# A block with attention and 64 experts on one core: token and expert stages in one instruction block, and a shared expert of split operands

## The chip, the core and the metric

The kernel runs on one core of one Trainium2 chip. The metric is the device time in microseconds (us) of one execution. Three runs of the kernel before took 2020.49 to 2024.04 us, with a median of 2023.24 us. One more execution was profiled; all rows below are from it.

Five engines run their own instruction streams: PE (TensorE, matmuls and transposes), ACT (ScalarE), DVE (VectorE), POOL (GpSimd) and SP (SyncE, which here only issues DMAs). They meet through semaphores.

## The reference

The input is x of 4096 tokens by 256. After a modulated layer norm, an attention block with a memory network gives a merged output; then comes a second norm and a feed-forward part with a shared expert and 64 routed experts:

```
h   = layernorm(x) * (1 + ca) + sa
x   = x + ga * attention_and_memory(h)          # windowed attention, a memory MLP of 256-1024-256,
                                                # one gradient step on it, two sigmoid gates
h   = layernorm(x) * (1 + cb) + sb
x   = x + gb * ffn(h)

ffn(h): shared = swiglu(h, shared_w1, shared_w2)                 # 256 -> 2 x 768 -> 256
        gates  = softmax(h @ wg.T); w, idx = top_k(gates, 8); w = w / sum(w)
        rank   = place of each (token, choice) in its expert's list; valid = rank < 160
        buf    = zeros(64, 160, 256) with the valid rows of h    # rows over capacity are dropped
        out    = swiglu(buf, expert_w1, expert_w2) per expert
        ffn    = shared + sum of w * out over each token's valid choices
```

## The kernel before, in words

There are three stages, each in a block of its own that ends with a barrier of all engines and the clearing of its semaphores.

`memory_stage` (stage 1, to about 763 us) does the attention and the memory's gradients. The diff doesn't touch it.

`token_stage` (stage 2, to about 1307 us) goes through the tokens in 8 chunks of 512. For chunk c, `body(c)` on PE does the memory MLP's up projection (8 blocks `z`) and its down projection `om`, then two gates with `linT`, the merge, the residual, the second norm's input turned to `hT`, and the logits with `wgT`. The routing and the shared expert of a chunk run one body later: in `body(c)`, for c from 1, DVE makes the gates' weights (`route`), PE the ranks (`ranks`), DVE the slot numbers (`slots_of`, which writes `index`), and PE the shared expert: `shared_up` (12 blocks of 2 matmuls with `s1T` as weights and `hT`, 128x512 each) and `shared_down` (24 matmuls with `gT` as weights and `s2T`, 128x256 each). ACT does the silu of a block, DVE the product `gT`. The memory MLP already uses the split form: an operand is held as a high and a low part of the type fp32r, and `mm_split` (line 82) makes three matmuls of each. The shared expert uses plain f32 matmuls (line 1148). In ordinary text "chunk 1" to "chunk 8" are the routed chunks; chunk 8 is routed after the last body.

A routed chunk is sent to its experts by POOL: each row of `row` (the token's 256 values, 64 gate weights, and its number) is written to `slots` in memory at the places in `index`. That is 32 `DMA_INDIRECT` instructions a chunk: 8 choices by 4 groups of 128 tokens (`scatter_rows`, line 1785). `pace` lets POOL go on from one choice to the next only when PE has reached a given point of the chunk, so the 32 instructions come in groups. There are two buffers `row0`, `row1` and two of `index`, each with its semaphore `row_out0`, `row_out1`; loops of ACT, DVE and POOL therefore do two chunks in a pass. Chunk 7's 32 are sent without `pace`. Of chunk 8, three choices (`HELD = 3`, 12 instructions) are sent at the end of stage 2 and the other 20 at the start of stage 3, from `last_row`; the semaphores `level0` to `level7` count their landing. SP loads the first expert's weights and its rows at the end of stage 2.

`expert_stage` (stage 3, 1310 to 2021 us) runs the 64 experts. For expert n, PE turns the rows (`turn_x`, 4 transposes, line 1937), does `down(n - 1)` (24 matmuls 128x160), `up(n)` (24 matmuls) and `turn_y(n - 1)` (4 transposes, line 1972). ACT copies `xT` and `yT` and does the silu; DVE makes `gT` in two halves g = 0 and 1 (line 1900) and after them the weighted rows `y` of expert n - 1 (`y_rows`, line 1888, 2 instructions), of which there is one buffer; before it writes, DVE waits until the rows of expert n - 2 have been added. POOL then adds them to the output in memory with 2 `DMA_INDIRECT` (line 1918), each expert's after the one before has landed (`added`). SP loads an expert's rows and weights one or two experts ahead, and of the first eight experts waits for the `level`s of chunk 8.

```python
            def pace(c, k):
                at = (None, ("sh_mm", (c - 1) * 2 * FC + 9), ("sh_mm", c * 2 * FC), ("so_mm", 2 * c),
                      ("z_mm", (c + 1) * HC + 5), ("lin_mm", (c + 1) * 4 + 1), ("om_mm", (c + 1) * 2 + 1),
                      ("om_mm", (c + 1) * 2 + 2))[k]
```

## Time and profile before

| | before |
|---|---|
| median of 3 runs | 2023.24 us (2020.49 to 2024.04) |
| the profiled execution | 2023.3 us, span 2021.6 us |
| PE busy | 1947.8 us (96%) |
| DVE busy | 1002.4 us (50%) |
| POOL busy | 926.9 us (46%) |
| ACT busy | 792.2 us (39%) |
| stage 1, stage 2, stage 3 | 0 to 763, 763 to 1307, 1310 to 2021.6 us |

The span runs from the first to the last recorded instruction. The page cuts it into 40 slices of 50.5 us; its digits are tenths of busy time. In a timeline a row is: start in us, duration in us, engine, line of kernel.py, operation, what is written from what, shape; "x48" says that 48 such instructions in a row are shown as one, and a bracket at the end gives idle time just before it and what ended that wait. "early" is the name of the buffer that also holds `hidden`. Ends of matmuls are modelled, so two PE rows can overlap a little.

### The profile page before, as it was taken

The page shows a single profiled execution, that of the slowest core. Times are in us where ns is not written, and L with a number is a line of the kernel's source. Part 1 is how long each engine was busy: PE and PEld are TensorE (multiplying, and loading weights), DVE is VectorE, ACT ScalarE, POOL GpSimd, SP SyncE. Part 2 cuts the span into 40 slices and gives each one's busy share as a digit, 9 for nine tenths or more (in the row PEclk, how much of TensorE's full clock was granted, in tenths as well). Part 3 has the DMA queues.
Part 4 walks back from the last instruction along what each step waited for, and adds up shares of the span by engine and source line. Part 5 has one row for each costly group of instructions (what it writes and reads, how often), then busy time and mean ns, then how long its engine had stood idle before and what let it go on. Part 6 is the DMA issues. An engine that isn't in the chain of part 4 may idle for free. (4 is left out here: it accounts for less than half of the span.)

```text
span 2021.6 us, 34864 instructions
## 1 busy us (share of the span) xinstructions
PE 1947.8 (96%) x12000; PEld 1668.9 (83%) x12000; DVE 1002.4 (50%) x2202; ACT 792.2 (39%) x1601; POOL 926.9 (46%) x667
## 2 busy tenths in 40 slices
PE   7999999999999998999999996889999999999996
PEld 5888888888888886667666673579999999999996
DVE  7877777777777775456545663312221222212221
ACT  6666666666666654343323431111121111111111
POOL 5656666665665650255555557242222222222222
PEclk9999999999999999999999998889999999999998
DMA  6211111111011103021110110267778777777774
GB/s 212 66 36 35 34 34 47 35 37 34 32 34 34 48 19 121 19 63 42 43 42 1 42 32 1 64 203 242 254 261 270 261 262 250 258 265 242 257 257 133
DMA packets 103840, 233.75 MB, mean 116 GB/s; under 512 B 20629, under 2 KB 84716, under 8 KB 95345
## 3 DMA queue, kind: packets, MB, share of 16 engines
q1 hardware_dynamic: 79216, 220.48, 31.1%
q0 software_dynamic: 24576, 12.69, 4.1%
q8 instruction: 24, 0.39, 0.1%
q14 instruction: 24, 0.19, 0.0%
HBM read 194.56 MB, written 78.45 MB: 135 GB/s over the span
## 5 line engine op out<-in xcount | busy, mean ns | idle before, releaser
L1785 POOL DMA_INDIRECT slots<-b_row,b_index x224 | 244.4, 1091 | 247.0 <-issue 141.2
L1900 DVE TENSOR_TENSOR c_gT<-bank,c_sil 128x480 f32<-128x480 f32 x128 | 84.2, 658 | 531.3 <-PE bank L1808 502.5
L1918 POOL DMA_INDIRECT out_rows<-c_y,c_x x96 | 134.0, 1395 | 366.7 <-DVE c_y L1888 347.1
L1808 PE MATMUL bank<-c_gT,c_w 128*128 128x160 f32 x1536 | 223.6, 302 | 4.5 <-issue 4.5
L1808 PE MATMUL bank<-c_xT,c_w 128*128 128x160 f32 x1536 | 217.6, 301 | 5.4 <-issue 5.4
L1808 PEld LDWEIGHTS bank<-c_xT,c_w 128*128 128x128 f32 x1536 | 213.2, 192 | 6.5 <-issue 6.5
L1808 PE MATMUL bank<-c_xT,early 128*128 128x160 f32 x1536 | 216.7, 301 | 0.5 <-ACT c_xT L1868 0.5
L1808 PEld LDWEIGHTS bank<-c_gT,c_w 128*128 128x128 f32 x1536 | 212.1, 191 | 4.7 <-issue 4.7
L1808 PEld LDWEIGHTS bank<-c_xT,early 128*128 128x128 f32 x1536 | 213.0, 192 | 0.8 <-ACT c_xT L1868 0.8
L1875 ACT ACTIVATE c_sil<-bank 128x480 f32<-128x480 f32 x128 | 73.0, 570 | 251.2 <-PE bank L1808 245.9
L1148 PE MATMUL bank<-b_hT,b_s1T 128*128 128x512 f32 x384 | 166.4, 592 | 0.0
L1148 PEld LDWEIGHTS bank<-b_hT,b_s1T 128*128 128x128 f32 x384 | 72.8, 190 | 90.5 <-issue 90.4
L439 POOL TENSOR_TENSOR last_row<-last_row,a_e 128x256 f32<-128x256 f32 x33 | 54.4, 1649 | 130.8 <-DVE a_e L694 129.2
L1861 ACT COPY c_yT<-bank 128x160 f32<-128x160 f32 x128 | 31.1, 295 | 190.1 <-PE bank L1808 182.0
L1918 POOL DMA_INDIRECT out_rows<-c_y,mod x32 | 44.8, 1399 | 130.7 <-DVE c_y L1888 113.0
L1148 PE MATMUL bank<-b_s2T,b_gT 128*128 128x256 f32 x384 | 88.4, 392 | 14.8 <-DVE b_gT L1489 14.8
L420 POOL TENSOR_TENSOR a_prob<-a_prob,a_prec 128x1024 f32<-128x1024 f32 x33 | 62.5, 1894 | 86.9 <-DVE a_prec L741 86.9
L1148 PEld LDWEIGHTS bank<-b_s2T,b_gT 128*128 128x128 f32 x384 | 75.7, 198 | 29.1 <-DVE b_gT L1489 15.2
L534 ACT ACTIVATE a_prob<-a_logit,a_npeak 128x256 f32<-128x256 f32 x132 | 65.6, 498 | 58.8 <-DVE a_npeak L723 58.8
L1489 DVE TENSOR_TENSOR b_gT<-bank,early 128x512 f32<-128x512 f32 x48 | 33.0, 691 | 106.3 <-PE bank L1148 101.1
L1338 ACT ACTIVATE early<-bank,b1c 128x512 f32<-128x512 f32 x64 | 44.1, 689 | 103.6 <-PE bank L82 101.0
L427 POOL TENSOR_TENSOR last_row<-early 128x1024 f32<-128x1024 f32 x32 | 77.0, 2408 | 12.1 <-ACT early L543 12.1
(298 smaller groups left out, 4601.3 us busy)
## 6 DMA issues: line engine op xcount, KB each, us to landing
early<-in_e1T SPq DMA_DIRECT2D x32, 1536.0 KB
c_w<-in_e2T SPq DMA_DIRECT2D x64, 768.0 KB
c_w<-in_e1T SPq DMA_DIRECT2D x32, 1536.0 KB
slots<-a_fill SPq DMA_DIRECT2D x16, 642.0 KB, 3.9
c_x<-slots SPq DMA_DIRECT2D x48, 200.6 KB
a_x_in<-in_x SPq DMA_DIRECT2D x32, 128.0 KB, 2.1
xT_tiles<-a_xT SPq DMA_DIRECT2D x32, 128.0 KB, 1.7
swaT_tiles<-a_swaT SPq DMA_DIRECT2D x32, 128.0 KB, 1.7
```

What stands on the lines that cost most here:

```text
L420: pool.tensor_tensor(prob[:], prob[:], prec[:].unsqueeze(2).to_broadcast([P, HEADS, 2 * P]), ALU.mult).then_inc(S("prob"), 1)
L427: pool.tensor_tensor(h[:], zb[:], sg[:], ALU.mult).then_inc(S("h"), 1)
L439: pool.tensor_tensor(e_sum[:], e_sum[:], e[:], ALU.add).then_inc(S("e_sum"), 1)
L534: ins = act.activation(prob[:, s, :], logit[:, s, :], ACT.Exp, bias=npeak[:, s:s + 1], accum_out=psums[:, s:s + 1])
L1148: return nc.tensor.matmul(out, lhsT, rhs, start=first, stop=last, skip_group_check=True)
L1338: act.activation(hidden[:, j, :], bank((BANK_Z if after else BANK_FIRST)[j]), ACT.Silu, bias=b1c[:, j:j + 1])\
L1489: dve.tensor_tensor(gT[:, j, :], bank(banks[2 * j + 1]), sil[j % 2], ALU.mult).then_inc(S("gT"), 1)
L1785: pool.indirect_dma_start(out=T["slots"], out_offset=bass.IndirectOffsetOnAxis(ap=index[:, t, k:k + 1], axis=0), in_=row[:, t, :], in_offs ...
L1808: return nc.tensor.matmul(out, lhsT, rhs, start=first, stop=last, skip_group_check=True)
L1875: act.activation(flat(sil[:, g * H:(g + 1) * H, :]), psum[1 + 2 * g][:, 0:H * CAP], ACT.Silu)\
L1900: dve.tensor_tensor(flat(gT[p][:, g * H:(g + 1) * H, :]), psum[2 + 2 * g][:, 0:H * CAP], flat(sil[:, g * H:(g + 1) * H, :]), ALU.mult).the ...
L1918: pool.indirect_dma_start(out=T["out"], out_offset=bass.IndirectOffsetOnAxis(ap=token, axis=0), in_=y[:, h, :], in_offset=None, bounds_che ...
```

## The change

Five things are changed.

1. Stages 2 and 3 stand in one block: each engine goes from its part of `token_stage` straight to its part of `expert_stage`, without a barrier between them; semaphores of both are kept to the end. `B(...)` in the expert stage is a semaphore of the token stage.
2. The scatters are not paced: 32 `DMA_INDIRECT` stand in one run, and chunk 8's 32 too (`HELD` is gone). There is one buffer `row` and one `index`, so that all loops do one chunk in a pass, and ACT, DVE and POOL wait for all of a chunk's scatters to land (`row_out`) before they write these.
3. The shared expert's operands `hT`, `gT`, `s1T` and `s2T` are split, and its matmuls go through `mm_split`. ACT makes the high parts (`hT_high`, `gT_high`), DVE the low ones. `gT` now lies in `hidden`, and its parts in `h2`. The raw weights are loaded into buffers that are free then (`row`, `last_row`, `hT`, and `hidden`) and split in the first body.
4. In the expert stage there are two buffers `y`, the semaphore `y` counts each half, DVE makes `y` between the two halves of `gT`, and PE's `turn_y` stands between the two halves of `up`.
5. The first expert's weights and the rows of the first experts are loaded by SP at new points.

The diff, cut to its core, with changes of indentation alone and hunk headings left out:

```diff
-    s1T = sb("s1T", [P, DC, 2 * FFN])
-    s2T = sb("s2T", [P, FC, D])
-    gT = sb("gT", [P, FC, CH])
+    s1T = split("s1T", [P, DC, 2 * FFN])
+    s2T = split("s2T", [P, FC, D])
...
+    hTs = split("hT", [P, DC, CH])
...
-    index = [sb(f"index{p}", [P, TPC, TOPK], U32) for p in range(2)]
-    row = [sb(f"row{p}", [P, TPC, ROW]) for p in range(2)]
+    index = sb("index", [P, TPC, TOPK], U32)
+    row = sb("row", [P, TPC, ROW])
...
-    sil = [hidden[:, FC + p, :] for p in range(2)]
+    gT, sil, gTs = hidden, [hidden[:, FC + p, :] for p in range(2)], h2
     x2_last, hm_last = xT, swaT
+    s1_flat = [flat(t[:]) for t in s1T]
+    s1_raw, at = [], 0
+    for t in (row, buf["last_row"], hT):
+        n = min(math.prod(t.shape[1:]), DC * 2 * FFN - at)
+        s1_raw.append((slice(at, at + n), flat(t[:])[:, 0:n]))
+        at += n
+    s2_raw = hidden[:, 0:FC // 2, :].rearrange("p j n -> p (j n)")
...
+        for cols, raw in s1_raw:
+            sp.dma_start(raw, T["s1T"].rearrange("p k n -> p (k n)")[:, cols]).then_inc(S("s1_in"), 16)
...
+        sp.wait_ge(S("h2_low"), 4)
+        sp.dma_start(s2_raw, T["s2T"].rearrange("p k n -> p (k n)")).then_inc(S("s2_in"), 16)
...
-    @block.gpsimd
-    def _(pool):
+    def gpsimd(pool):
...
-        def tokens(c, row, p=None):
-            if p is not None and (not isinstance(c, int) or c > 2):
-                wait_apart(pool, S(f"row_out{p}"), sent(c, p), S("passed_pool"))
+        def tokens(c, row):
+            if not isinstance(c, int) or c > 1:
+                wait_apart(pool, S("row_out"), (c - 1) * LIST, S("passed_pool"))
...
-        def pace(c, k):
...
             wait_apart(pool, S("index"), c, S("passed_pool"))
-            for k in ks:
-                if step:
-                    step(c, k)
-                scatter_rows(pool, T, row, index, (k,), last_slot, done)
+            scatter_rows(pool, T, row, index, ks, last_slot, done)
...
-        pool.wait_ge(S("route_const"), 1)
-        def routed_chunk(c, p, step):
-            tokens(c, row[p], p)
...
-        with pool.Fori(3, LAST, 2) as c:
-            routed_chunk(c, 1, pace)
-            routed_chunk(c + 1, 0, pace)
-        routed_chunk(LAST, 1, None)
+        pool.wait_ge(S("s1_low"), len(s1_raw))
+        tokens(1, row)
+        scatter(1, row, index, range(TOPK), lambda k: S("row_out"))
+        with pool.Fori(2, CHUNKS) as c:
+            tokens(c, row)
+            scatter(c, row, index, range(TOPK), lambda k: S("row_out"))
...
+        scatter(CHUNKS, buf["last_row"], buf["last_index"], range(TOPK), lambda k: S(f"level{k}"))
...
+            act.wait_ge(S("hT"), 2 * c)
+            act.copy(flat(hTs[0][:]), flat(hT[:])).then_inc(S("hT_high"), 1)
...
-            wait_past(act, S(f"row_out{p}"), sent(c, p))
+        def copy_rows(c, hm, row):
+            wait_past(act, S("row_out"), (c - 1) * LIST)
             act.copy(row[:, :, 0:D], hm[:]).then_inc(S("row_x"), 1)
+        def gT_high(c, j):
+            act.wait_ge(S("gT"), (c - 1) * FC + j + 1)
+            act.copy(gTs[0][:, j, :], gT[:, j, :]).then_inc(S("gT_high"), 1)
...
                 silu(c, banks, j)
+                if j > 0:
+                    gT_high(c, j - 1)
+            gT_high(c, FC - 1)
...
                     act.wait_ge(S("z_mm"), c * HC + j + 1)
-                    if j >= FC:
-                        wait_past(act, S("gT"), FC * (c - 1))
+                    wait_past(act, S("so_mm"), 2 * (c - 1))
...
+        act.wait_ge(S("s2_in"), 16)
+        act.copy(flat(s2T[0][:]), s2_raw).then_inc(S("s2_high"), 1)
+        act.wait_ge(S("s2_low"), 1)
+        body(1, True, True)
...
+            if row is not buf["last_row"]:
+                wait_past(dve, S("row_out"), (c - 1) * LIST)
...
+        def gT_low(c, j):
+            dve.wait_ge(S("gT_high"), (c - 1) * FC + j + 1)
+            low(gTs[1][:, j, :], gT[:, j, :], gTs[0][:, j, :]).then_inc(S("gT_low"), 1)
         def gated(c, banks, j):
                 gated(c, banks, j)
+                if j > 0:
+                    gT_low(c, j - 1)
+            gT_low(c, FC - 1)
...
-                route(c, row[p], p)
+                hT_low(c)
...
+                dve.wait_ge(S("s2_high"), 1)
+                low(flat(s2T[1][:]), s2_raw, flat(s2T[0][:])).then_inc(S("s2_low"), 1)
...
-                    ins = mm(bank(banks[i]), s1T[:, k, col:col + P], hT[:, k, :], k == 0, k == DC - 1)
+                    ins = mm_split(nc, bank(banks[i]), cut(s1T, slice(None), k, slice(col, col + P)),
+                                   cut(hTs, slice(None), k, slice(None)), k == 0, k == DC - 1)
...
-                        pe.wait_ge(S("gT"), (c - 1) * FC + max(k + 1, ready))
+                        pe.wait_ge(S("gT_low"), (c - 1) * FC + max(k, 2) + 1)
                         seen = k
-                    ins = mm(psum[6 + g][:, t * D:(t + 1) * D], gT[:, k, (2 * g + t) * P:(2 * g + t + 1) * P],
-                             s2T[:, k, :], k == 0, k == FC - 1)
+                    ins = mm_split(nc, psum[6 + g][:, t * D:(t + 1) * D],
+                                   cut(gTs, slice(None), k, slice((2 * g + t) * P, (2 * g + t + 1) * P)),
+                                   cut(s2T, slice(None), k, slice(None)), k == 0, k == FC - 1)
...
             pe.wait_ge(S("lg"), c)
+            pe.wait_ge(S("hT_low"), c)
...
+        pe.wait_ge(S("s1_low"), len(s1_raw))
+        pe.wait_ge(S("s2_low"), 1)
...
-    y = sb("y", [HALF, 2, D])
+    y = [sb(f"y{p}", [HALF, 2, D]) for p in range(2)]
...
-            if isinstance(n, int) and n >= HELD:
-                sp.wait_ge(S(f"level{n}"), 16 * TPC)
+            if isinstance(n, int):
+                sp.wait_ge(B(f"level{n}"), 16 * TPC)
+            sp.dma_start(x[q], slot_rows(T, n)).then_inc(S(f"x_in{q}"), 16)
...
+                sp.wait_ge(B(f"level{k}"), 16 * TPC)
+        first_w1 = flat(w1[0][:])
+        sp.wait_ge(B("gT_low"), CHUNKS * FC - 3)
+        sp.dma_start(first_w1[:, 0:2 * FFN], T["e1T"][0, :, 0, :]).then_inc(S("w1_in0"), 16)
+        sp.wait_ge(B("row_out"), 16 * TPC * TOPK * (CHUNKS - 1))
+        sp.wait_ge(B("om_mm"), DC * CHUNKS)
+        step(0, 0, 1, 1)
+        sp.wait_ge(B("gT_low"), CHUNKS * FC)
+        sp.dma_start(first_w1[:, 2 * FFN:], T["e1T"][0, :, 1, :]).then_inc(S("w1_in0"), 16)
+        step(1, 1, 1, 1)
+        sp.wait_ge(B("base"), 2 * CHUNKS)
...
             dve.wait_ge(S("yR_mm"), n + 1)
-            wait_past(dve, S("added"), n * 32)
+            wait_past(dve, S("added"), (n - 1) * 32)
             for h in range(2):
...
-            ins.then_inc(S("y"), 1)
+                dve.scalar_tensor_tensor(out=y[q % 2][:, h, :], in0=psum[6][0:HALF, h * D:(h + 1) * D],
+                                         scalar=x[q][:, h, bass.ds(D + n, 1)], in1=mod[0:HALF, 5, :],
+                                         op0=ALU.mult, op1=ALU.mult).then_inc(S("y"), 1)
...
-            if not isinstance(n, int) or n >= 1:
-                y_rows(n - 1, (q - 1) % 4)
+                if g == 0 and (not isinstance(n, int) or n >= 1):
+                    y_rows(n - 1, (q - 1) % 4)
...
-            wait_apart(pool, S("y"), n + 1, S("passed_pool"))
             for h in range(2):
+                wait_apart(pool, S("y"), 2 * n + h + 1, S("passed_pool"))
...
+        pool.wait_ge(B("base_out"), 16 * (CHUNKS - 1))
         pool.wait_ge(S("base_out"), 16)
...
-            wait_past(pe, S(f"x_in{q}"), (rows_in - (1 if q == 0 else 0)) * 16)
+            pe.wait_ge(S(f"x_in{q}"), rows_in * 16)
...
                     ins.then_inc(S("h_mm"), 1)
+                if g == 0 and late:
+                    turn_y(n - 1)
...
             if late:
+                if isinstance(n, int) and n == 1:
+                    pe.wait_ge(B("base_raw"), 2 * CHUNKS)
                 down(n - 1, 1 - p, weights_in - (1 - p))
...
-        run(expert_stage, "c_", buf)
...
+            with ExitStack() as during:
+                by_token = token_stage(nc, during, T, buf, psum, tokens)
+        with ExitStack() as during:
+            by_expert = expert_stage(nc, during, T, buf, psum, experts, tokens)
+            with nc.Block() as block:
+                @block.sync
+                def _(sp):
+                    by_token[0](sp)
+                    by_expert[0](sp)
```

How it moves instructions, at three places. First POOL's loop over chunks, before; each of its two halves is one chunk, and a row with "waits" is the first of a choice. The names behind "waits" are those that the semaphores' numbers had in the first stage, and tell only that there is a wait:

```order
L1256 COPY b_row<-b_token 128x4 [waits a_wo_in]
L1258 TENSOR_SCALAR b_token<-b_token 128x4 [waits a_x_pre3]
L1785 DMA slots<-b_row,b_index 10240x321 [waits a_small_in,a_xm,a_x_in0,a_x_pre5]
L1785 DMA slots<-b_row,b_index 10240x321 x3
L63 ISA
L1785 DMA slots<-b_row,b_index 10240x321 [waits a_mod_mm]
L1785 DMA slots<-b_row,b_index 10240x321 x3
L63 ISA
L1785 DMA slots<-b_row,b_index 10240x321 [waits a_mod_mm]
L1785 DMA slots<-b_row,b_index 10240x321 x3
L1785 DMA slots<-b_row,b_index 10240x321 [waits a_x_pre4]
```

After, the same loop:

```order
L1246 COPY b_row<-b_token 128x4 [waits a_wo_in]
L1248 TENSOR_SCALAR b_token<-b_token 128x4 [waits a_xT_first]
L1800 DMA slots<-b_row,b_index 10240x321 [waits a_mem_zero,a_ident,a_ones,a_zeroed]
L1800 DMA slots<-b_row,b_index 10240x321 x31
L1262 REGISTER_ALU
L1262 COMPARE_AND_BRANCH
```

The waits between the choices are gone, and the loop holds one chunk instead of two.

Second, DVE in the shared expert of a chunk of the loop, before (`gT` of blocks j):

```order
L1489 TENSOR_TENSOR b_gT<-bank,early 128x512 [waits a_x_pre4,a_mod_mm]
L1485 REGISTER_ALU
L1486 REGISTER_ALU [waits a_ones]
L1489 TENSOR_TENSOR b_gT<-bank,early 128x512 [waits a_x_pre4,a_mod_mm]
L1485 REGISTER_ALU
L1486 REGISTER_ALU [waits a_ones]
L1489 TENSOR_TENSOR b_gT<-bank,early 128x512 [waits a_x_pre4,a_mod_mm]
```

After ("early" is now where `gT` is written, `b_h_low` where its low part goes):

```order
L1487 TENSOR_TENSOR early<-bank,early 128x512 [waits a_fill_zero,a_e_sum]
L1390 TENSOR_TENSOR b_h_low<-early,b_h_high 128x512 [waits a_d_zero]
L1483 REGISTER_ALU
L1484 REGISTER_ALU [waits a_h_low]
L1487 TENSOR_TENSOR early<-bank,early 128x512 [waits a_fill_zero,a_e_sum]
L1390 TENSOR_TENSOR b_h_low<-early,b_h_high 128x512 [waits a_d_zero]
L1483 REGISTER_ALU
L1484 REGISTER_ALU [waits a_h_low]
L1487 TENSOR_TENSOR early<-bank,early 128x512 [waits a_fill_zero,a_e_sum]
```

Between two products of DVE there is now a subtraction of the same size, which waits for ACT's copy.

Third, PE in the first experts, before: `turn_x` of expert 1 (line 1937), `down` of expert 0, `up` of expert 1, `turn_y` of expert 0 (line 1972):

```order
L1808 MATMUL bank<-c_gT,c_w_1 128x160 [waits a_x_pre2,a_small_in,a_wmod_in0]
L1808 MATMUL bank<-c_gT,c_w_1 128x160 x5
L1808 MATMUL bank<-c_gT,c_w_1 128x160 [waits a_x_pre2]
L1808 MATMUL bank<-c_gT,c_w_1 128x160 x5
L1808 MATMUL bank<-c_xT,early 128x160 [waits a_x_pre3,a_x_pre1,a_w2T_in0]
L1808 MATMUL bank<-c_xT,early 128x160 x5
L1808 MATMUL bank<-c_xT,early 128x160 [waits a_x_pre2]
L1808 MATMUL bank<-c_xT,early 128x160 x5
L1808 MATMUL bank<-c_xT,early 128x160 [waits a_x_pre3]
L1808 MATMUL bank<-c_xT,early 128x160 x5
L1808 MATMUL bank<-c_xT,early 128x160 [waits a_x_pre2]
L1808 MATMUL bank<-c_xT,early 128x160 x5
L1972 MATMUL bank<-ident,c_yT 80x128 [waits a_xm,a_small_in]
```

After (`down` and `up` are line 1822 there, `turn_y` line 1988):

```order
L1822 MATMUL bank<-c_gT,c_w_0 128x160 [waits a_cond_s,a_z_mm,a_xm]
L1822 MATMUL bank<-c_gT,c_w_0 128x160 x5
L1822 MATMUL bank<-c_gT,c_w_0 128x160 [waits a_cond_s]
L1822 MATMUL bank<-c_gT,c_w_0 128x160 x5
L1822 MATMUL bank<-c_xT,c_w_1 128x160 [waits a_xT_mm,a_dz_low,a_x_pre5]
L1822 MATMUL bank<-c_xT,c_w_1 128x160 x5
L1822 MATMUL bank<-c_xT,c_w_1 128x160 [waits a_cond_s]
L1822 MATMUL bank<-c_xT,c_w_1 128x160 x5
L1988 MATMUL bank<-ident,c_yT 80x128 [waits a_kv_zero,a_z_mm]
L1988 MATMUL bank<-ident,c_yT 80x128 x3
L1822 MATMUL bank<-c_xT,c_w_1 128x160 [waits a_xT_mm]
L1822 MATMUL bank<-c_xT,c_w_1 128x160 x5
```

The four transposes of `turn_y` stand between the halves of `up` where they stood behind it.

## Rows read from the trace of the kernel before

**Rows 1.** The page: 40 slices, PE's busy tenths and its granted clock.
```profile
PE   7999999999999998999999996889999999999996
PEclk9999999999999999999999998889999999999998
```

**Rows 2.** Windows: stretch, length, each engine's busy (count), PEclk, DMA share, GB/s.
```profile
1340.00:1700.00 360.00, 360.00 (x2720) 359.42 (x2720) 73.66 (x136) 69.47 (x171) 95.01 (x68) 0.99 0.77 256
```

**Rows 3.** Timeline of PE, 1020 to 1090 us, one chunk of the loop.
```profile
1023.05 20.76 PE L1148 MATMUL bank<-b_hT,b_s1T 128*128 128x512 f32 x48
1043.65 10.52 PE L1148 MATMUL bank<-b_s2T,b_gT 128*128 128x256 f32 x48
...
1054.81 0.48 PE L82 MATMUL bank<-pair_high,w1T_high 128*128 128x512 f32 x1
...
1065.89 1.88 PE L1148 MATMUL bank<-b_swaT,b_linT 128*128 128x512 f32 x4
1067.61 1.04 PE L1596 MATMUL bank<-ident,b_hm 128*128 128x128 f32 x8
...
1086.87 13.47 PE L1148 MATMUL bank<-b_hT,b_s1T 128*128 128x512 f32 x31
```

**Rows 4.** Timeline of PE, 409 to 412 us, split matmuls of 256 columns in stage 1.
```profile
409.06 0.28 PE L82 MATMUL bank<-w2T_high,pair_high 128*128 128x256 f32 x1
...
411.46 1.02 PE L239 MATMUL bank<-a_woT,a_oT 128*128 128x256 f32 x4
```

**Rows 5.** Timeline of ACT and DVE, 1010 to 1066 us.
```profile
1010.50 1.05 ACT L1314 COPY b_row<-b_hm 128x1024 f32<-128x1024 f32 x1
...
1024.19 0.23 DVE L1473 TENSOR_SCALAR b_index<-b_slot 128x32 uint32<-128x32 f32 x1
...
1048.01 1.21 DVE L1400 TENSOR_TENSOR pair_low<-b_xT,pair_high 128x1024 fp32r<-128x1024 f32 x1
...
1058.43 0.61 ACT L1343 CAST b_h_high<-early 128x512 fp32r<-128x512 f32 x1
...
1065.45 1.22 DVE L1542 TENSOR_TENSOR b_hm<-b_hm,mod 128x1024 f32<-128x1024 f32 x1
```

**Rows 6.** Timeline of DVE and POOL: a paced scatter; chunk 7's index, first and last scatter.
```profile
1048.11 1.96 POOL L1785 DMA_INDIRECT slots<-b_row,b_index  x1 [0.30 <-issue]
...
1215.65 0.22 DVE L1473 TENSOR_SCALAR b_index<-b_slot 128x32 uint32<-128x32 f32 x1
...
1219.33 1.07 POOL L1785 DMA_INDIRECT slots<-b_row,b_index  x1 [1.11 <-issue]
...
1259.84 0.97 POOL L1785 DMA_INDIRECT slots<-b_row,b_index  x1 [0.31 <-issue]
```

**Rows 7.** Timeline of all engines, 1240 to 1340 us, end of stage 2, start of stage 3.
```profile
1243.02 3.65 PE L1148 MATMUL bank<-b_wgT,b_hT 128*128 128x64 f32 x16 [6.00 <-issue]
...
1264.82 0.42 DVE L1417 TENSOR_REDUCE b_lmax<-bank 128x4 f32<-128x256 f32 x1 [29.68 <-remote]
...
1281.94 0.18 DVE L1473 TENSOR_SCALAR last_index<-b_slot 128x32 uint32<-128x32 f32 x1
...
1297.51 0.98 POOL L1785 DMA_INDIRECT slots<-last_row,last_index  x1 [0.30 <-issue]
...
1310.67 0.97 POOL L1785 DMA_INDIRECT slots<-last_row,last_index  x1 [12.19 <-POOLq L100]
...
1339.16 0.49 ACT L1861 COPY c_yT<-bank 128x160 f32<-128x160 f32 x2 [8.15 <-DMA b_wgT<-in_wgT]
```

**Rows 8.** Timeline of PE, experts 2 and 3; DVE at the last expert.
```profile
1350.20 6.68 PE L1808 MATMUL bank<-c_xT,early 128*128 128x160 f32 x48
...
1360.74 6.68 PE L1808 MATMUL bank<-c_xT,c_w 128*128 128x160 f32 x48
...
2007.26 0.87 DVE L1888 SCALAR_TENSOR_TENSOR c_y<-bank,c_x,mod 80x256 f32<-80x256 f32 x2 [6.02 <-DMA out_rows<-c_y,c_x]
```

**Rows 9.** Waits, 1340 to 2020 us: who waited for what, us in total, times, longest us.
```profile
DVE c_y L1888 <- DMA out_rows<-c_y,c_x: 22.5, 16, 6.0
```

1390 lines of the change are left out of this document (686 added, 704 removed).

## The prediction

> **What bounds the kernel now.** I read the page first: PE is busy 9 tenths or more nearly everywhere, but in slices 24 to 27 (1213 to 1365 us) it falls to 6, 8 and 8, and its granted clock to 8 [rows 1]. A window behind it, 1340 to 1700 us, has PE busy for all 360 [rows 2]. So there are three regimes. (a) The loop over chunks is bound by PE: from the shared expert's first matmul of one chunk (1023.05) to the next one's (1086.87) are 63.82 us [rows 3]. (b) The seam of stages 2 and 3 has waits. (c) The experts are bound by PE at 10.54 us each: 1360.74 less 1350.20 [rows 8].
>
> In the loop, one chunk's `shared_up` takes 20.60 us (1023.05 to 1043.65) and `shared_down` 10.4 (its row says 10.52 with a modelled end; from its start to the next `z` at 1054.81, with eight transposes between, are 11.16) [rows 3].
>
> The seam holds a thing the code doesn't explain. Chunk 7's scatters are the only run of 32 without `pace` in stage 2, 1219.33 to 1260.8 [rows 6]. PE's logits begin at 1243.02 and take 3.65 us, so they end at 1246.67; DVE's instruction that waits for them starts at 1264.82, 18.1 us late and 4.0 us after the last scatter ends [rows 7]. The 20 scatters in stage 3 begin at 1310.67; there a copy by ACT of PE's result comes at 1339.16 after 8.15 us of waiting [rows 7]. The 12 scatters of chunk 8 that end at 1297.51 + 0.98 lie beside PE at work and delay nothing that I can see. I read this as: while POOL sends more than about 12 scatters back to back, a signal of PE reaches the others late. I know no cause; the price is measured.
>
> **The change, part by part.** All sums are made against the profiled execution, 2023.3 us with a span of 2021.6, so 1.7 us lie around it; it equals the median of the runs, 2023.24.
>
> *Split shared expert.* The memory MLP's `z` is 48 split matmuls of 512 columns, 1054.81 to 1065.89 [rows 3]: 0.231 us each. `shared_up` has 24 x 3 = 72, so 16.6 us for 20.60. Of 256 columns, 21 take 2.40 us (409.06 to 411.46) [rows 4], 0.114 each, so 72 are 8.2, and 0.3 that I add for the wait on the last low part makes 8.5, for 10.4. A chunk saves 4.0 + 1.9 = 5.9 us, and the period falls from 63.8 to 57.9. Six chunks lie before chunk 7's index: 35 us less 1 to 2 at the start (the raw weights are split in the first body: DVE's low part of `s2T`, 1536 columns at 1.21 us for 1024 [rows 5] = 1.8 us, stands before a residual that PE waits for). Net 33.
>
> What is added beside: ACT gets 1.05 for `hT_high` (the 1024-column copy at 1010.50) and 6 x 0.61 (the cast at 1058.43) = 4.7 us; DVE gets 1.21 + 6 x 0.61 = 4.9 us [rows 5]. Over the span ACT is 39% busy and DVE 50%, and in the shared expert each now waits for the other: `gT` 0.7, its high part 0.61, its low part 0.61, with the next block's product queued behind on DVE. PE needs 12 split matmuls, 2.8 us, for such a block, so all of it lies beside PE. The one close place is `hm`: it is ready at 1066.67 (1065.45 + 1.22) [rows 5] when PE wants it at 1067.61 [rows 3]. That is 0.9 us of slack; if DVE comes later there, up to 2 us a chunk are lost, and nothing can be gained. I take 0, since the added work ends before the merge, whose chain PE waits for in any case.
>
> *One row buffer.* Nothing hides a chunk's scatters behind the next one's any more. They start 0.8 us after `index` (1024.19 + 0.23, 1.4 us into `shared_up` [rows 3, 5]). Unpaced, 32 take 41.5 us (1219.33 to 1259.84 + 0.97) [rows 6], so they are issued at 44 of 57.9 us after `shared_up` starts, landed at 46 to 50 with contention. The first to write the buffer is ACT's copy, at 1010.50 [rows 5] and so 51.3 us after a `shared_up` in a period of 63.8, 45.4 in one of 57.9. Behind it on ACT stand the gates' sigmoids, which PE needs before its next `shared_up` 12.5 us later; I give the copy 8 us of that. So the single buffer costs 0 until the landing comes after 53 us, that is until a scatter takes 1.5 us with its gap in the mean, where now it is 41.5 / 32 = 1.3. One beside long DVE instructions took 1.96 where one alone takes 0.97 [rows 6]; if half of them did, it would cost 7 us a chunk, which I keep as a part of rival C.
>
> The Trainium skill (DMA: Bandwidth & Descriptors, section SWDGE vs HWDGE vs iDMA) says that the rings are SBUF state that GpSimd writes, "the same SBUF state DVE locks GpSimd out of". The 1.96 us beside a DVE subtraction of 1.21 us agrees, and the rule speaks against this change, which adds seven such instructions a chunk: by it they would add 7 x 1 us and bring a chunk's run to 48.5 us, just to the point where the buffer begins to cost.
>
> *The seam.* Chunk 7's scatters begin at its index + 0.8. Before, from that index (1215.87) to chunk 8's index (1281.94 + 0.18) were 66.2 us: 48.9 to DVE's late start (1264.82), 17.3 after it. After, the delayed signal comes again 4 us after the last scatter, so 46.3 us after the index; then 15.5 (the matmuls left of `shared_down` are some 2.5 cheaper, a high and a low part of `gT` stand in between). Chunk 7's index moves to 1215.9 - 33 = 1182.9, chunk 8's to 1244.7: 37.4 us earlier, 4.4 of it here. From there to expert 2 were 68.1 us (1282.1 to 1350.20) [rows 7, 8]. Without late signals it would be 44: stage 2's rest (1307 - 1282.1) less 5.9, 4 for the first turned rows and their copy, without the barrier, and two periods of 10.54. With them: the run of 32 starts 0.8 after the index, ends at 42.3, and the last late signal comes 3 us after it (the 20 of before end at 1310.67 + 20 x 1.28 = 1336.2, ACT starts at 1339.16 [rows 7]), and one expert of 10.54 stands behind it: 56. I take 56, since the cause that stretched both runs is still there; 44 and 68 are the bounds. Expert 2 then starts at 1300.7, 49.5 us earlier.
>
> *Experts.* PE has no idle time from 1340 to 1700 [rows 2], so a second `y` gains nothing there. At the end DVE waits 6.02 us for the add to land [rows 8]: with two buffers the last expert's rows no longer wait for the one before, and what is left is the order of the adds: 0 to 6, I take 2. In total 49.5 + 2 = 51.5, so 2023.3 - 51.5 = 1972 us.
>
> **The rivals.** B, the slower side: late signals in every chunk. In the loop before, `pace` let at most 12 scatters go in a row in this trace; the change has 32 in each chunk. If what is seen at 1243 to 1264 [rows 7] holds there, PE's z blocks for the next chunk wait for a copy by ACT that is released 4 us after the last scatter, at 1.4 + 0.8 + 41.5 + 4 = 47.7 us in the chunk, while PE has done `shared_up` and `shared_down` (16.6 + 8.5) and stands in `z` at about 28. That is about 20 us a chunk: 6 x 20 on top of 1972 = 2092. It turns the sign from 51.5 / 6 = 8.6 us a chunk. For it speaks that it happens in both unpaced runs longer than 12; against it, that both lie where the instruction streams leave a loop or enter a new block, and that chunks 1 to 6, of which more rows fit, were never sent so.
>
> C: a milder delay of 4 to 8 us a chunk, since 24 us into chunk 7's run PE had waited for only 6 us (the idle time in its row at 1243.02 [rows 7]), so that lateness grows within a run, or by scatters stretched beside DVE: 1972 + 24 to 48 = 1996 to 2020.
>
> A2: no late signals at all, since the barrier or the loop's exit is their cause. Chunk 8's logits would then be done 1246.67 - 1215.87 - 4 = 27 us after chunk 7's index and not 46.3, and the second part takes 44 and not 56: 1972 - 19 - 12 = 1941. For it speaks that both places are where PE's instructions run from a loop into code used once; against it, that the 12 scatters of chunk 8 lie in such code too, without a wait. The Trainium skill (Runtime: NRT & Kernel Launch, section Instruction fetch mechanics) has a rule by which this would come about: a taken branch to a page that isn't held forces a fetch before execution goes on. No row shows such a fetch of 18 us, so the chance stays small.
>
> D: the adds. DVE now makes `y` before the second half of `gT`, so an add that lands late would stop PE. Before, DVE waited for an add in 16 of 61 experts, 6.0 us at most and 22.5 in all [rows 9], with one buffer and behind both halves of `gT`, and PE never. If each expert lost 1 us by it, 60 us, it would be 2032; with two buffers an add has a whole period more, so little speaks for it.
>
> **How the numbers follow.** My forecast 0.36, A2 0.13, C 0.16, B 0.28, D 0.04, the rest (a gain under 0.2%, some loss of the one buffer) 0.03. A measurement of this kernel can tell 0.2% (4 us) from nothing. Faster: 0.36 + 0.13 + 0.15 = 0.64; slower: B, D and a hundredth of C, 0.33; same 0.03. The range runs from 1937, a little under A2, to 2090, where it cuts about half of B; the forecast's own range is 1956 to 1996: the seam's bounds 44 and 68 give 1960 and 1984, the tail's 0 and 6 the lower end, and up to 2 us a chunk the upper.
>
> **What would show it.** The loop: 72 split matmuls of `shared_up` in 16.6 us; the period from one `shared_up` to the next 58 us (B: 75 or more, with idle before ACT's copies or PE's z blocks while scatters run). Scatters: 32 in 41 to 48 us in each chunk. The seam: expert 2's `up` at about 1301 us, and again a DVE instruction that starts some 4 us after chunk 7's last scatter. Experts at 10.54 us each. I am wrong if the loop's period is over 60 us or under 57, or if the experts' period moves.

## The result: slower by 6.7%, all of it in the loop over chunks

| | before | after |
|---|---|---|
| median | 2022.73 us (8 runs) | 2158.05 us (8 runs) |
| ratio of the fast runs | | 1.0668, 95% interval 1.0653 to 1.0683 |
| span of the profiled execution | 2021.6 us | 2156.2 us |

The changed kernel is 135 us slower, where 51 us less were forecast. The page of the profile after, its 40 slices of 53.9 us, PE's busy tenths and its granted clock (compare [rows 1]):

```profile
PE   7999999999999989749489476768999999999997
...
PEclk9999999999999999779799797778999999999998
```

Where PE was at 9 tenths in the loop it now swings between 4 and 9, and the clock drops with it. To say how much each part gave, I cut both traces at the same events: the end of the instruction that writes `index` in chunks 1, 7 and 8, expert 2's `up`, and the last expert's `up`. Windows: stretch, length, busy us of PE, PEld, DVE, ACT and POOL (with counts), PEclk, DMA share, GB/s. Before:

```profile
832.90:1215.90 383.00, 383.00 (x1454) 256.84 (x1453) 215.75 (x530) 135.15 (x204) 213.72 (x202) 1.00 0.13 37
1215.90:1282.10 66.20, 45.39 (x143) 28.19 (x142) 25.46 (x78) 10.48 (x15) 34.58 (x37) 0.82 0.02 1
1282.10:1350.20 68.10, 55.02 (x243) 43.77 (x242) 12.78 (x21) 6.33 (x13) 33.08 (x33) 0.87 0.45 146
1350.20:1993.00 642.80, 642.80 (x4882) 641.75 (x4881) 132.03 (x243) 125.18 (x305) 168.92 (x122) 1.00 0.77 257
1993.00:2021.60 28.60, 11.02 (x82) 10.50 (x80) 3.59 (x8) 2.11 (x6) 8.37 (x6) 0.73 0.15 17
```

After:

```profile
834.80:1356.10 521.30, 376.85 (x1741) 299.84 (x1741) 243.16 (x571) 160.03 (x246) 197.31 (x204) 0.84 0.09 28
1356.10:1415.20 59.10, 41.96 (x199) 35.86 (x198) 30.25 (x86) 14.94 (x22) 34.81 (x34) 0.77 0.02 1
1415.20:1486.30 71.10, 48.02 (x282) 43.66 (x281) 16.38 (x27) 9.52 (x19) 35.08 (x34) 0.78 0.43 136
1486.30:2129.20 642.90, 642.90 (x4882) 641.81 (x4881) 131.10 (x244) 125.41 (x305) 167.56 (x120) 1.00 0.78 258
2129.20:2156.20 27.00, 11.05 (x82) 10.53 (x80) 3.04 (x6) 2.12 (x6) 8.38 (x6) 0.78 0.17 18
```

| stretch | before | after | change | forecast |
|---|---|---|---|---|
| up to chunk 1's index | 832.9 | 834.8 | +1.9 | +2 |
| chunks 1 to 7 | 383.0 | 521.3 | +138.3 | -35 |
| chunk 7's index to chunk 8's | 66.2 | 59.1 | -7.1 | -4 |
| chunk 8's index to expert 2 | 68.1 | 71.1 | +3.0 | -12 |
| experts 2 to 63 | 642.8 | 642.9 | +0.1 | 0 |
| tail | 28.6 | 27.0 | -1.6 | -2 |
| sum | | | +134.6 | -51 |

The first row of the two tables is the answer: before, PE was busy 383.0 of 383.0 us, now 376.9 of 521.3, at a mean granted clock of 0.84 instead of 1.00. The period is 85 to 92 us in five of the six chunks and 71.8 in one, instead of 63.8.

What PE waits for there, on the timeline of all engines in chunk 2 (the end of `shared_up`, the start of `shared_down`):

```profile
930.70 0.40 PE L81 MATMUL bank<-b_hT_high,b_s1T_low 128*128 128x512 f32 x1
...
932.01 0.69 DVE L1487 TENSOR_TENSOR early<-bank,early 128x512 f32<-128x512 f32 x1 [3.79 <-PE bank L81]
...
934.89 0.39 PE L81 MATMUL bank<-b_hT_high,b_s1T_low 128*128 128x512 f32 x1
...
936.07 0.28 PE L81 MATMUL bank<-b_s2T_high,b_h_low 128*128 128x256 f32 x1
...
937.66 0.60 ACT L1295 ACTIVATE early<-bank 128x512 f32<-128x512 f32 x1 [7.45 <-remote]
...
945.45 0.69 DVE L1487 TENSOR_TENSOR early<-bank,early 128x512 f32<-128x512 f32 x1 [12.14 <-remote]
...
946.79 0.58 PE L81 MATMUL bank<-b_s2T_high,b_h_high 128*128 128x256 f32 x1 [10.45 <-issue]
...
957.34 0.60 ACT L1295 ACTIVATE early<-bank 128x512 f32<-128x512 f32 x1 [18.58 <-remote]
...
960.69 0.98 POOL L1800 DMA_INDIRECT slots<-b_row,b_index  x1 [0.30 <-issue]
...
965.80 0.69 DVE L1487 TENSOR_TENSOR early<-bank,early 128x512 f32<-128x512 f32 x1 [19.06 <-remote]
...
967.14 0.58 PE L81 MATMUL bank<-b_s2T_high,b_h_high 128*128 128x256 f32 x1 [19.34 <-DVE b_h_low L1390]
```

`shared_up` makes 12 blocks, here numbered 0 to 11; ACT takes the even ones and DVE the odd ones, so that a pair gives one `gT`. PE starts the last matmul of `shared_up` at 934.89. DVE's product for the last `gT` waits for that signal, and starts at 965.80, after 19.06 us of waiting for a releaser that the profile can't name ("remote"); ACT's silu for it starts at 957.34. The last scatter of the chunk ends at 960.69 + 0.98 = 961.67, so DVE starts 4.1 us after it, as the seam before had shown (4.0 us [rows 6, 7]). Then PE, which had run dry at 936.35 and 947.80, goes on. It is the late signal of the rival B. It doesn't come with a jump: block 7 is done at 929.69 and DVE starts on it 2.3 us later, at 932.01; block 8 ends at 931.09 (its last matmul is the first row) and ACT starts 6.6 us later, at 937.66; then 13.0, 23.5 and 30.5 us for the blocks 9, 10 and 11. The trace's record of the semaphore that PE raises at each block says the same: in chunk 3, where it has all 12, they are 0.0 (six times), 0.7, 2.2, 5.8, 12.2, 24.8 and 30.4 us behind the ends of the blocks. So the lateness begins some 8 us after the first scatter of the run, which is at 920.5 in chunk 2 and 1012.1 in chunk 3, and grows. The group of these products tells the sum (columns: count, busy, mean ns, idle before and its releasers), after:

```profile
L1487 DVE TENSOR_TENSOR early<-bank,early 128x512 f32<-128x512 f32 x48 | 33.1, 690 | 196.2 <-remote 137.2 <-PE bank L81 38.6 <-ACT early L1295 17.0
```

137.2 us of waiting for remote releases in 48 products; before the change the same group (line 1489) was idle for 106.3 us, 101.1 of them for PE's results and none for a remote release.

### The profile page after: what moved, and what is told of

The parts are those of the page before. It is cut to its first block, busy times and chain, and to the rows that moved or that the text cites. A ratio compares the mean times of both kernels' runs of the same rounds, so it can differ in the third digit from the quotient of the medians.

```text
span 2156.2 us, 35996 instructions
## 1 busy us (share of the span) xinstructions
PE 1932.8 (90%) x12384; PEld 1720.9 (80%) x12384; DVE 1043.8 (48%) x2262; ACT 830.3 (39%) x1661; POOL 912.0 (42%) x667
## 4 chain that ended last, share of the span: by engine, by line
PE 52%; another core or an unknown queue 7%; issue 4%; DVE 1%; ACT 0%; POOLq 0%; ACTq 0%; DVEq 0%; POOL 0%
PE bank L1822 29%; PE bank L81 16%; PE bank L1146 3%; PE bank L1988 1%; PE bank L1951 1%; PE bank L1606 1%; DVE b_h_low L1390 0%; DVE early L1487 0%; ACT b_h_high L1289 0%; ACT early L1295 0%; POOLq L2023 0%; DVE b_s2T_low L1390 0%; DVE b_g L1474 0%; DVE b_g L1476 0%
## 5 line engine op out<-in xcount | busy, mean ns | idle before, releaser
L1800 POOL DMA_INDIRECT slots<-b_row,b_index x224 | 227.5, 1016 | 374.8 <-DVE b_index L1467 253.5
L1822 PE MATMUL bank<-c_xT,early 128*128 128x160 f32 x1536 | 221.6, 301 | 7.6 <-ACT c_xT L1889 7.6
L81 PE MATMUL bank<-b_s2T_high,b_h_high 128*128 128x256 f32 x192 | 67.3, 350 | 147.7 <-DVE b_h_low L1390 98.8
L81 PEld LDWEIGHTS bank<-b_s2T_high,b_h_high 128*128 128x128 f32 x192 | 46.2, 240 | 151.3 <-DVE b_h_low L1390 101.4
L1487 DVE TENSOR_TENSOR early<-bank,early 128x512 f32<-128x512 f32 x48 | 33.1, 690 | 196.2 <-remote 137.2
L1295 ACT ACTIVATE early<-bank 128x512 f32<-128x512 f32 x48 | 28.7, 598 | 184.2 <-remote 110.8
L429 POOL TENSOR_TENSOR early<-last_row,early 128x1024 f32<-128x1024 f32 x33 | 78.4, 2376 | 6.7 <-DVE last_row L746 2.1
```

The lines of the kernel that those rows point to most:

```text
L81: ins = nc.tensor.matmul(out, a, b, start=first and i == 0, stop=last and i == 2, skip_group_check=True)
L429: pool.tensor_tensor(om[:], h[:], om[:], ALU.mult).then_inc(S("h_om"), 1)
L1800: pool.indirect_dma_start(out=T["slots"], out_offset=bass.IndirectOffsetOnAxis(ap=index[:, t, k:k + 1], axis=0), in_=row[:, t, :], in_offs ...
L1822: return nc.tensor.matmul(out, lhsT, rhs, start=first, stop=last, skip_group_check=True)
```

## Experiments

All times are medians; ratios are against runs of the kernel before on the same chip. The period is from one chunk's index to the next one's; there are six, between the indices of chunks 1 and 7.

**1. The kernel before, unpaced.**

```diff
-            routed_chunk(1, 1, pace)
-            routed_chunk(2, 0, pace)
+            routed_chunk(1, 1, None)
+            routed_chunk(2, 0, None)
...
-                routed_chunk(c, 1, pace)
-                routed_chunk(c + 1, 0, pace)
+                routed_chunk(c, 1, None)
+                routed_chunk(c + 1, 0, None)
```

> The kernel before with one thing changed: chunks 1 to 6 are scattered without pace, 32 DMA_INDIRECT in a run; two row buffers, f32 shared expert and barriers stay. Theory L (long runs of scatters make PE's signals late, whatever else is in the kernel): the waits of DVE and ACT on PE's shared_up blocks appear in these chunks too, 10 to 30 us each, so 2080 to 2180 us. Rival S (the split form's chain gT, high part, low part is the cause, or the single buffer): no new waits, 2015 to 2030 us.

Measured: 2132.99 us, ratio 1.0534 (1.0510 to 1.0558). Nothing but `pace` is changed, so long runs of scatters cost 110 us by themselves: periods of 80 to 86 us. The lateness begins later in a run than in the changed kernel: in chunk 4 those of the first 13.5 us of the run come at once, and the last three blocks are 1.3, 4.5 and 10.5 us late. Its timeline also shows something that the signals alone don't, in the second half of a run:

```profile
1022.59 7.35 PE L1148 MATMUL bank<-b_s2T,b_gT 128*128 128x256 f32 x25 [4.53 <-DVE b_gT L1489]
...
1030.30 0.47 PE L1148 MATMUL bank<-b_s2T,b_gT 128*128 128x256 f32 x1 [0.36 <-issue]
...
1032.38 0.44 PE L1148 MATMUL bank<-b_s2T,b_gT 128*128 128x256 f32 x1 [1.61 <-issue]
...
1033.81 0.59 PE L1148 MATMUL bank<-b_s2T,b_gT 128*128 128x256 f32 x1 [0.98 <-issue]
...
1035.91 1.31 PE L1148 MATMUL bank<-b_s2T,b_gT 128*128 128x256 f32 x2 [1.51 <-issue]
...
1038.04 0.58 PE L1148 MATMUL bank<-b_s2T,b_gT 128*128 128x256 f32 x1 [0.82 <-issue]
...
1040.87 0.59 PE L1148 MATMUL bank<-b_s2T,b_gT 128*128 128x256 f32 x1 [0.63 <-issue]
...
1042.97 2.29 PE L1148 MATMUL bank<-b_s2T,b_gT 128*128 128x256 f32 x5 [1.51 <-issue]
...
1043.19 0.69 DVE L1503 TENSOR_TENSOR b_g<-bank,mod 128x512 f32<-128x512 f32 x1 [15.98 <-remote]
```

The last `gT` is made at 1021.84, so nothing holds PE in `shared_down` from there. It does 25 matmuls in 7.35 us, and from 1030.3 on one or two at a time, with 0.4 to 1.6 us between them that wait for nothing ("issue"); at 1042.97, 3.4 us after the last scatter (1038.59 + 0.97), it runs again. So it is not a lost message: PE's own intake of work slows down together with its signals, while DVE's signals to ACT and to PE come at once. In chunk 7 of the changed kernel, 35 us into its run of scatters, a product of DVE ends at 1391.73 + 0.68 = 1392.41 and ACT's copy of it starts at 1392.44; DVE's low part ends at 1392.33 + 0.68 = 1393.01 and PE starts on it at 1393.06:

```profile
1391.73 0.68 DVE L1487 TENSOR_TENSOR early<-bank,early 128x512 f32<-128x512 f32 x1
...
1392.33 0.68 DVE L1390 TENSOR_TENSOR b_h_low<-early,b_h_high 128x512 fp32r<-128x512 f32 x1
1392.44 0.62 ACT L1289 CAST b_h_high<-early 128x512 fp32r<-128x512 f32 x1 [0.18 <-DVE early L1487]
...
1393.06 0.58 PE L81 MATMUL bank<-b_s2T_high,b_h_high 128*128 128x256 f32 x1 [6.29 <-DVE b_h_low L1390]
```

**2. The changed kernel with pace.** Even chunks use `last_row` and `last_index`, which chunk 8 alone had, so that two buffers fit and `pace` can reach over the chunk's end as before; loops again do two chunks.

```diff
-    index = sb("index", [P, TPC, TOPK], U32)
-    row = sb("row", [P, TPC, ROW])
+    row1 = sb("row", [P, TPC, ROW])
+    row = (buf["last_row"], row1)
+    index = (buf["last_index"], sb("index", [P, TPC, TOPK], U32))
...
+        routed_chunk(1, 1, pace)
+        routed_chunk(2, 0, pace)
+        with pool.Fori(3, LAST, 2) as c:
+            routed_chunk(c, 1, pace)
+            routed_chunk(c + 1, 0, pace)
+        routed_chunk(LAST, 1, None)
```

> The changed kernel with pace put back in chunks 1 to 6, and with two row buffers for it (odd chunks use row, even ones last_row); chunks 7 and 8 stay unpaced, split shared expert, one block and two y stay. Theory L: the loop's period falls to about 58 us from 90, six chunks save some 30 each: 1965 to 1990 us, faster than both kernels. Rival S: the split chain waits on, period 80 to 90 us, over 2100 us.

Measured: 1998.11 us, ratio 0.9871 (0.9854 to 0.9887), period 58.8 to 59.0. With pace the split form waits for nothing in the loop. The time is 8 us over the range expected; what is left lies in chunks 7 and 8, unpaced (66.7 us from index to index, 71 to expert 2; with the breaks of the fourth experiment 41.5 and 54).

**3. Two row buffers alone** (`pace` gone from the edit above).

> As the run before but without pace: the changed kernel with two row buffers alone. Theory L: the late signals stay, 2140 to 2170 us. Rival O (the changed kernel's loss is that one buffer is not free in time): the period falls to about 58, under 2000 us.

Measured: 2173.61 us, one run, periods of 84 to 92; 4 us over the range, and as slow as with one buffer. The single buffer was not what cost.

**4. Breaks that wait for nobody.** Two buffers, and in place of `pace`:

```diff
+            if k in (2, 4, 6):
+                pool.memset(rest_buf[:], 0.0).then_inc(S("rested"), 1)
+                wait_apart(pool, S("rested"), (c - 1) * 3 + k // 2, S("passed_pool"))
```

> Two row buffers, no pace on PE, but POOL clears 2048 columns of a buffer of its own (about 2 us) after the 8th, 16th and 24th scatter of every chunk, 7 and 8 too. Theory L1 (a run without a break is what delays signals, a break of 2 us clears it): waits vanish, 1940 to 1990 us. Theory L2 (it is the rate over tens of us, or breaks must be longer): most of the waits stay, over 2080 us.

Measured: 1964.54 us, one run, period 59 to 60. Timed again:

> The fourth kernel again (changed kernel, two row buffers, POOL's breaks of 2.7 us after the 8th, 16th and 24th scatter of each chunk), now timed: 1960 to 1970 us, the fastest so far, by 0.973 of the kernel before. If one look flattered it: 1975 or more.

Measured: 1967.38 us, ratio 0.9749 (0.9725 to 0.9773). POOL in the first of these two runs, one break of a chunk:

```profile
902.14 0.97 POOL L1824 DMA_INDIRECT slots<-last_row,last_index  x1 [0.30 <-issue]
903.42 0.97 POOL L1824 DMA_INDIRECT slots<-last_row,last_index  x1 [0.30 <-issue]
904.37 1.85 POOL L1259 MEMSET b_rest_buf<- 128x2048 f32 x1
907.04 0.97 POOL L1824 DMA_INDIRECT slots<-last_row,last_index  x1 [0.82 <-POOL b_rest_buf L1259]
```

Three breaks in which POOL sends nothing for 2.7 us (from 903.42 + 0.97 to 907.04) take away nearly all the waits: in the timed run PE waits 3.0 us for `hT` in all over the six chunks. POOL doesn't look at PE here, so what `pace` did was not to wait for the right event but to break the run.

**5. Breaks in the change as it is**, with its one row buffer.

> The changed kernel as it is, one row buffer included, with one addition: POOL clears 2048 columns of a buffer of its own (1.85 us, with its waits 2.7) after the 8th, 16th and 24th scatter of every chunk. Theory L1 (an unbroken run delays PE's signals): they come in time, and since the run of 32 is then 49 us and lands before the buffer is wanted at 53: 1960 to 1975 us. Rival O (with one buffer the breaks push the landing past the point where ACT's copy is wanted): 5 us a chunk or more lost, 1990 us or over.

Measured: 1976.49 us, ratio 0.9777 (0.9757 to 0.9797), 1.5 us over the range. One added instruction, three times a chunk, turns 6.7% slower into 2.2% faster. The period is 59 to 63 and not 59.5: now the one buffer does cost, 2.4 us a chunk (PE waits up to 3.9 us for `om` behind DVE's write of it).

**6, 7. Short breaks.** The same with 384 columns cleared (breaks of 1.2 us), and with 64 columns cleared before each scatter.

> As the run before, with breaks of 384 cleared columns, about 0.4 us, 1.2 us from one scatter's end to the next instead of 0.3. If what counts is that the run is broken at all: 1955 to 1975 us. If it is the length of the break, or POOL's share of time: between that and 2158 us, over 2020.

Measured: 2066.07 us, one run, periods of 60 to 83: late signals in part.

> The changed kernel with a break before each of a chunk's scatters but the first, the clearing of 64 columns, 0.15 us, with the wait for it. All breaks together are 20 to 35 us a chunk, so that the run is 60 to 75 us; none of them is 2 us. If the mean rate of scatters is what delays the signals: no late signals, and what is lost is only the one buffer's wait, some 10 to 20 us a chunk. If a long break is needed: late signals stay as they are, over 2158 us.

Measured: 2083.38 us, one run. The runs are 65 to 69 us, 2.0 to 2.2 us a scatter, and the periods, 72 to 76, are the run and the buffer's wait behind it; `shared_down` waits for nothing. No break is longer than 1 us, and that is enough.

**8. The kernel before with breaks** of 2.7 us in place of `pace`, and in chunk 7.

> The kernel before with such breaks of 2.7 us after the 8th, 16th and 24th scatter in place of pace in chunks 1 to 6, and in chunk 7 too; the f32 shared expert, the blocks and chunk 8 stay. Theory L1: no late signals in chunks 1 to 7; against the kernel before the 18 us of chunk 7 are saved: 2000 to 2010 us. The difference to the first run of this set is then what the split form, the one block and two y are worth, 35 to 45 us. Rival P (pace on PE's events does something that mere breaks don't): over 2040 us.

Measured: 2009.59 us, ratio 0.9941 (0.9922 to 0.9960). 41.1 us from chunk 7's index to chunk 8's instead of 66.2: the seam's first wait was the same thing. 0.9941 against 0.9749 is what split form, one block, two `y` and the breaks in chunk 8, which this kernel hasn't, are worth together, 39 us.

**9, 10. How many per us.** Breaks of 1.8 us (1024 columns) after every 8th; and two buffers with the shortest break before every second scatter.

> As that one, with 1024 cleared columns: breaks of about 1.8 us, 8 scatters in 11.9 us, 1.49 each. Rate theory (PE's signals are served late when scatters come faster than about one in 1.45 us, in the mean over some ten of them): still just served, runs 2.7 us shorter, 1958 to 1966 us. Break theory (a pause has to be over 2 us): late signals in part, over 1990 us.

Measured: 1970.14 us, ratio 0.9767 (0.9742 to 0.9792), period 60 to 63: a little above the range, with 2 us of waiting before the gates and none at `gT`. The edge is near.

> Two row buffers, and a break of the shortest kind (64 columns, 1.0 us between the scatters' ends and starts instead of 0.3) before every second scatter: 1.63 us a scatter in the mean, as with the breaks of 2.7 us after every 8th, but no break longer than 1 us. Rate theory: no late signals, 1955 to 1975 us. Break theory: as without breaks, over 2100 us.

Measured: 1966.67 us, one run, period 58.8 to 58.9 in all six. No break is longer than 1 us here and PE waits for nothing, while breaks of 1.2 us after every 8th did not do (experiment 6): the rate over the run counts, not the length of a break.

**11. Half of the rows.** The other half is left out.

```diff
-                out=T["slots"], out_offset=bass.IndirectOffsetOnAxis(ap=index[:, t, k:k + 1], axis=0),
-                in_=row[:, t, :], in_offset=None, ...
+                out=T["slots"], out_offset=bass.IndirectOffsetOnAxis(ap=index[0:64, t, k:k + 1], axis=0),
+                in_=row[0:64, t, :], in_offset=None, ...
```

> The changed kernel as it is, unpaced and unbroken, but each scatter sends 64 of its 128 rows, so that half of the tokens' rows are left out. If what counts is the number of scatter instructions: signals as late as before, 2140 us or over if a scatter takes as long as now. If it is the descriptors that POOL writes for each row: half of them at the same or a little higher rate of instructions is under what is served, no late signals, 1930 to 1970 us.

Measured: 2190.14 us, one run, periods 85 to 92. A scatter of 64 rows takes 0.90 us instead of 0.97, so they come every 1.21 us for the most part, and PE is as late as with 128. It is the instruction that counts, not its rows. Nor is it data: in the changed kernel, from 1265 to 1307 us, beside waits of PE of 10.4 and 19.4 us, all DMAs of the core move 0.02 MB.

**12. Plain DMAs.** The same rows go to fixed places of `slots`; the routing is left out.

```diff
-            pool.indirect_dma_start(
-                out=T["slots"], out_offset=bass.IndirectOffsetOnAxis(ap=index[:, t, k:k + 1], axis=0),
-                in_=row[:, t, :], ...
+            pool.dma_start(T["slots"][(k * TPC + t) * P:(k * TPC + t + 1) * P, :], row[:, t, :]) ...
```

> The changed kernel as it is, but each of a chunk's 32 indirect scatters is a plain DMA of the same 128 rows to fixed places of slots, issued by POOL one after another; the routing of rows is left out. If any DMA of POOL at such a rate delays PE's signals: over 2100 us. If it is the indirect form, or its software path: no late signals, 1930 to 1975 us.

Measured: 1943.29 us, one run, period 58.8 to 58.9. The 32 DMAs of a chunk take 0.54 us each and 17 us in all (22 in one chunk), over twice the rate, and PE waits for none of them. In the changed kernel the signals are late from some 8 us into a run on; here all 12 signals of `shared_up` come within 0.1 us of the ends of their blocks, in each of the chunks 1 to 7, and in chunk 2 the last of them comes 15 us into the run (893.4 to 908.5). So it is the indirect form. That a run of plain DMAs far longer than 17 us would do it too isn't excluded.

**13 to 15. The edge, and a better kernel.** A short break before every fourth scatter; the same in chunks 7 and 8 only, with every second in chunks 1 to 6; and every second throughout, timed.

> Two row buffers, a shortest break (1.0 us instead of 0.3) before every fourth scatter: 1.28 + 0.7 / 4 = 1.45 us a scatter in the mean, and some more where DVE stretches them. Rate theory: between the 1.49 that was served and the 1.39 that was not, so it says where the edge is: under 1975 us if it is below 1.45, 1990 to 2070 if above.

Measured: 1962.78 us, one run, period 58.8 to 61.7.

> Breaks before every second scatter in chunks 1 to 6, and before every fourth in chunks 7 and 8, whose scatters stand one after another on POOL before expert 3 can have its rows. Against the next run it is 2 x 8 x 0.7 = 11 us less on POOL. If the edge is below 1.45 us: 5 to 10 us faster than the next run, 1956 to 1962 us. If above: late signals at the end, 5 to 15 us slower than it.

Measured: 1958.69 us, ratio 0.9681 (0.9662 to 0.9700).

> The run with breaks before every second scatter again, timed: 1962 to 1970 us.

Measured: 1966.57 us, ratio 0.9726 (0.9708 to 0.9744).

The mixed one is the fastest of the kernels that do the whole work. What it has over the last one is in chunk 8: its 32 scatters take 45.7 us and not 50.9, so that the experts' rows lie ready sooner. With every second throughout, PE waits 5.9 us for an expert's rows after expert 2 has begun, and experts 2 to 63 take 654.7 us; here they take 647.3. Its windows, cut as above:

```profile
837.40:1190.50 353.10, 352.06 (x1742) 280.59 (x1741) 243.54 (x571) 160.26 (x246) 234.93 (x294) 1.00 0.14 41
1190.50:1229.20 38.70, 37.08 (x199) 32.16 (x198) 30.50 (x86) 14.73 (x22) 26.17 (x30) 0.91 0.02 1
1229.20:1285.30 56.10, 46.15 (x282) 42.34 (x281) 16.53 (x27) 9.50 (x19) 39.28 (x49) 0.94 0.56 180
1285.30:1932.60 647.30, 644.90 (x4881) 643.44 (x4881) 131.10 (x244) 125.20 (x305) 172.09 (x124) 1.00 0.77 255
1932.60:1959.60 27.00, 11.05 (x82) 10.53 (x80) 3.04 (x6) 2.11 (x6) 8.37 (x6) 0.77 0.16 18
```

PE is busy 352.1 of 353.1 us in the loop at full clock. Put in order of the rate, a chunk's run from its first scatter's start to its last one's end, divided by 32 (chunks 1 to 6, each with the period that begins at its index):

| kernel | us a scatter | period of a chunk |
|---|---|---|
| half rows | 1.20 to 1.29 | 85 to 92 |
| changed kernel | 1.27 to 1.33 | 85 to 92 |
| the same, its chunk 4 | 1.44 | 72 |
| two buffers, unbroken | 1.27 to 1.33 | 84 to 92 |
| kernel before, unpaced (63.8 with pace) | 1.31 to 1.34 | 80 to 86 |
| breaks of 1.2 us after 8 | 1.38 to 1.50 | 60 to 83 |
| breaks of 1.8 us after 8 | 1.53 to 1.60 | 60.0 to 62.8 |
| short break before every 4th | 1.54 to 1.64 | 58.8 to 61.7 |
| breaks of 2.7 us after 8, two buffers | 1.57 to 1.65 | 58.6 to 60.7 |
| short break before every 2nd | 1.72 to 1.78 | 58.8 to 58.9 |
| pace on PE's events | 1.77 to 1.78 | 58.8 to 59.0 |

Between about 1.45 and 1.55 us a scatter PE goes from stalled to nearly free. The rate puts the kernels in order, but not each single chunk: with breaks of 1.2 us one chunk at 1.45 has a period of 60.2 us and one at 1.50 has 71.5. The change's own 1.28 is under the edge.

Two things set a run's rate beside its breaks. One is DVE: in the paced kernel with two buffers (experiment 2) 7 to 9 of a chunk's 32 scatters are stretched beside DVE's work, by 4 to 6 us in all, in the changed kernel's stalled chunks 2, 3, 5 and 6, where DVE idles, none or one. The other is seen in chunk 4 of the changed kernel, the one in which PE stands still before `shared_down` for 9 us and not 30. There POOL stops by itself for 2.9 us in the middle of the run, for a reason that the profile doesn't show, and the late signals arrive in that pause:

```profile
1125.97 0.69 DVE L1487 TENSOR_TENSOR early<-bank,early 128x512 f32<-128x512 f32 x1 [9.32 <-remote]
1126.89 1.23 POOL L1800 DMA_INDIRECT slots<-b_row,b_index  x1 [2.93 <-issue]
```

That is one case, but it is what the breaks of experiments 4 to 10 do on purpose.

## Why the prediction was wrong

**The loop: wrong, and by the step that chose between forecast and B.** I read the late signals in both unpaced runs and priced them, then left them out of chunks 1 to 6, because both runs lay "where the instruction streams leave a loop or enter a new block". No row stood behind that. What the rows had in common was the number of scatters in a row, and the change made every chunk such a run. The first run shows that it was enough.

In numbers: of the 186 us between 1972 and 2158, 168 are these stalls (521.3 less the 353.1 that the six chunks take in the paced or mixed kernel), for which the forecast had nothing; 12 are the seam and 5 the split form.

**B: right in its mechanism, wrong in its place and size.** It gave 20 us a chunk and 2092; measured were 32.8 in chunk 2 (91.7 less the 58.9 of the paced kernel), 28 in the mean of the six, and 2158. The end of the wait came where B put it, 4 us after the last scatter. The start did not: B let PE reach `z` at 28 us in the chunk. But the signals grow late from some 8 us into the run on, which is inside `shared_up`, and not only after 12 scatters. C had said that the lateness grows within a run; so it does, but to 30 us and not to 4 to 8. `shared_down` needs six `gT`, each a round trip PE, DVE, ACT, DVE, PE, and PE stops at 936.35, 18.4 us in the chunk: it stands still for 10.45 + 19.34 = 29.8 us. The rest of the 32.8 us is PE's clock, granted 0.50 from 967 to 973 us after the long idle time, the lower of its two levels: `shared_down` then runs at 0.21 us a matmul and not 0.12, for 26 matmuls:

```profile
967.00:973.00 6.00, 5.86 (x26) 5.79 (x27) 5.51 (x7) 0.15 (x1) 0.00 (x0) 0.50 0.00 0
975.00:985.00 10.00, 10.00 (x59) 8.76 (x58) 6.97 (x21) 4.28 (x7) 0.00 (x0) 1.00 0.57 183
```
```profile
967.52 0.42 PE L81 MATMUL bank<-b_s2T_low,b_h_high 128*128 128x256 f32 x1
967.74 0.41 PE L81 MATMUL bank<-b_s2T_high,b_h_low 128*128 128x256 f32 x1
...
976.93 0.28 PE L81 MATMUL bank<-b_s2T_low,b_h_high 128*128 128x256 f32 x1
977.05 0.28 PE L81 MATMUL bank<-b_s2T_high,b_h_low 128*128 128x256 f32 x1
```


**The split form: right in kind, 1 us a chunk too good.** In the fastest kernel's chunk 2:

```profile
894.60 0.80 PE L81 MATMUL bank<-b_hT_high,b_s1T_high 128*128 128x512 f32 x1
...
911.79 0.28 PE L81 MATMUL bank<-b_s2T_high,b_h_high 128*128 128x256 f32 x1
```
```profile
...
921.02 1.04 PE L1631 MATMUL bank<-ident,b_g 128*128 128x128 f32 x8
```

`shared_up` is 911.79 - 894.60 = 17.2 us, not 16.6, of which 0.4 are its first matmul, after f32 ones; `shared_down` 921.02 - 911.79 = 9.2, not 8.5. Its matmuls start 0.118 us apart, where stage 1's short series of 21 had given 0.114, which makes 8.5 us; the other 0.7 us are five longer steps (0.22 to 0.44 us) among its first 17, while it takes over the last `gT`, for which the sum had 0.3. The period fell by 63.8 - 58.9 = 4.9 us, not 5.9. The added ACT and DVE work costs PE no more than this, and the slack of 0.9 us at `hm` held: PE is busy 352.1 of 353.1 us.

**The one buffer: right.** Unpaced it costs nothing (in the changed kernel and the two-buffer one five or all six periods stand at 84 to 92 us). I put its edge at 1.5 us a scatter; with breaks the rate is 1.6, and it costs 2.4 us a chunk.

The run of 48.5 us that I worked out from the Trainium skill's sentence on the rings did not come in the changed kernel: 41 to 46 us, since DVE idles there. Where PE is served, DVE stretches a run by 4 to 6 us (experiment 2). The sentence goes on "during 2-port perf mode", a condition that I had left out; no run here shows in which mode these subtractions run.

**The seam: -7.1 and +3.0 for -4.4 and -12.1.** The first part is near in its number, 59.1 for 61.8, but by luck. I had DVE's instruction behind the logits wait until 4 us after the last scatter, 46.3 us after the index:

```profile
1390.93 0.42 DVE L1407 TENSOR_REDUCE b_lmax<-bank 128x4 f32<-128x256 f32 x1 [11.66 <-remote]
```

It starts 1390.93 - 1356.13 = 34.8 us after the index, 9.9 us before the last scatter ends; after it PE takes in its matmuls one at a time until about 1403. In the kernel before, unpaced (experiment 1), the same stretch is 58.2 us with plain f32 matmuls, so the split form isn't needed for it. With chunks 1 to 6 paced (experiment 2) DVE does wait until 4.1 us after the last scatter, and the stretch is 66.7 us. Why the three differ I can't say. The second part did not come: I had let experts 0 and 1 run beside the late signals. In the changed kernel `shared_down` of chunk 8 is itself held up between 1433 and 1448 us, and expert 0's `up` starts at 1463.0, 47.8 us after the index, when the run of 32 is over. The one block gives nothing while the scatters of chunk 8 run unbroken; with breaks of 1.8 or 2.7 us after every 8th, or before every 2nd or 4th, the stretch is 44 to 58 us, about what I had forecast for the unbroken one; but experts 2 to 63 then take 2 to 12 us more than 642.9.

**Experts and tail: right.** 10.54 us each; the tail is 1.6 us shorter for 2 (two `y` and the earlier `turn_y` were not tried apart). Rival D didn't happen: expert 2 to 63 took 642.9 us for 642.8.

**A2 fell too**: its cause, the loop's exit or the barrier, is excluded by the first run, where the signals are late inside the loop. The rule that bore on it, of the Trainium skill (Runtime: NRT & Kernel Launch, section Instruction fetch mechanics), on a fetch of code after a taken branch, finds nothing here: PE slows inside straight code, and the changed kernel's trace has no packet of its two instruction queues from 988 to 1340 us, over the stalls of chunks 3 to 6.

What stays open is which part of PE's sequencer is slowed by indirect DMAs of POOL, and through what. The runs show that DVE's signals aren't late, that rows and bytes don't matter, and the rate. Open too is why the lateness begins 8 us into a run in the changed kernel and 15 us in the kernel before: PE takes in about twice as many matmuls per us there (one per 0.23 us in `shared_up`, where the f32 form has one per 0.43), but that was not tried by itself.

## What to carry to other kernels

A wait that seems useless, as `pace` here, may do its work by spacing and not by what it waits for: undo it alone, in the old kernel, before it goes together with a gain. When a trace shows an effect without a cause, price the change as if the effect came wherever its visible conditions come (here: in every long run of indirect DMAs), and give the exemptions a row or no weight. Runs of indirect DMAs on POOL beside a busy PE are cheap to break: a small clear before every second or fourth one, with a second row buffer, made the changed kernel 9% faster here (2158 to 1959 us).

## What the runs showed of the hardware

- Indirect DMAs issued by POOL one every 1.28 us slow PE: from 8 us (changed kernel) or 15 us (kernel before, unpaced) into the run on its signals to DVE and ACT are late, up to 30.5 us, and it takes in one matmul per 1.5 us or so; 3 to 4 us after the last one it is at full rate. At 1.72 us or more apart nothing is seen, at 1.53 to 1.65 at most 4 us a chunk, nor is anything in the 12 at 1.28 us of [rows 7], beside f32 matmuls.
- A pause of 2.9 us in such a run lets the late signals through (chunk 4 of the changed kernel, 1123.96 to 1126.89).
- It doesn't depend on rows (64 or 128) or bytes (0.02 MB in 42 us); plain DMAs of POOL at 0.54 us each, 32 in a row (17 us), don't do it.
- An indirect DMA takes POOL 0.97 us for 128 rows and 0.90 for 64.
- fp32r matmuls of 256 columns start 0.118 us apart in `shared_down` and 0.114 in a series of 21 in stage 1, at full clock; of 512 columns 0.233 in `shared_up`. At the granted clock of 0.50 the 256-column ones are 0.21 apart.
